# Two stages of a graph kernel: two program blocks, or one over a memory map drawn by hand

## The diff under test

The diff is cut; most of the full one is indentation.

- Both stages run in one program block: each engine goes from its last instruction of stage 1 to its first of stage 2. The places of stage 2's tiles are given by hand, over those of stage 1 that are done with.
- Each expert's weights have one place, used by layer 1 and then layer 2. Layer 2's weights of an expert are asked for when that expert's layer-1 rows are stored; the last pair to arrive (expert 3) is waited for at slot 12 only.
- The rows of the first edge group (`X2[0]`) go where the weights of expert 0 lay, as eight loads of 250 KB, one in each of slots 14 to 21.
- The bits (which edge tile touches which window) and the negated `dst` are made by VectorE in stage 1, at the end of the lists and ahead of `entries_ready`; the row numbers (`iota_w`) by GpSimd in slots 2 to 11.
- Of the zeroing of `SUM`, VectorE now does 6 of 10 parts, ScalarE 4, GpSimd none.
- At the end the rows of `x_mid` come in one load, asked for after the last group but one, and no longer in two, the second after the last group.

```diff
-def experts_block(nc, dram, keep):
+def experts_stage(nc, ctx, dram, keep):
...
+    keep["x2"] = nc.alloc_sbuf_tensor_at("X20", [P, G, D], F32, offset=weight_rows + 3 * 2 * KT * D * 4)
...
-            weights(NE - 1, 0, 0, even_loaded)
+        weights(0, 0)
...
-            weights(NE - 2, 1, 0, odd_loaded)
+        weights(1, 0)
...
-            for e in range(2):
-                weights(e, e, 1, early_loaded)
+        for e in range(2, NE):
+            weights(e, 0)
             for e in range(NE):
                 for t in range(NT):
                     sp.wait_ge(h1_ready, e * NT + t + 1)
                     sp.dma_start(dram["hidden"][...], H1[:, e, t, :]).then_inc(h1_stored, 16)
+            weights(e, 1)
                 if e < 2:
-                    weights(NE - 1 - e, e + 2, 0, (even_loaded, odd_loaded)[e])
                     bias(e, e + 2, 0)
-                else:
-                    weights(5 - e, 5 - e, 1, (even_loaded, odd_loaded)[e - 2])
...
             for j in range(SLOTS):
...
+            if j >= TR + 2 and j < TR + 2 + G:
+                t = j - TR - 2
+                sp.dma_start(keep["x2"][0:EP, t, :], dram["edge_attr"][t * EP:(t + 1) * EP, :]).then_inc(keep["x2_loaded"], 16)
...
+            if 1 < j < NT + 2:                                    # GpSimd, at the end of slot j
+                w = j - 2
+                step(nc.gpsimd.iota(keep["numbers"][:, :], [[1, P]], base=w * P, channel_multiplier=0))
+                step(nc.gpsimd.tensor_copy(keep["iota_w"][:, w * P:(w + 1) * P], keep["numbers"][:, :]))
...
                 step(nc.vector.tensor_copy(WHEREI[:, :, :], WHERE[:, :, :]))
...
+            flags()                                               # makes the bits, negates dst
                 dve.sem_inc(entries_ready, 1)
...
             turn_row(0)                                           # TensorE, ahead of the slots
             pe.wait_ge(dense_read, NE * NT)
-            pe.wait_ge(early_loaded, 64)
-            pe.wait_ge(even_loaded, 96)
-            pe.wait_ge(odd_loaded, 96)
             slots(pe, slot)
...
+                if isinstance(j, int) and j == TR:                # in a slot, ahead of its products
+                    pe.wait_ge(w_loaded[NE - 1], 64)
...
+                for loaded in w_loaded[:NE - 1]:                  # slot 0, behind near() and turn_own()
+                    pe.wait_ge(loaded, 64)
...
-            sp.dma_start(X2[0][0:EP, :, :], dram["edge_attr"][0:G * EP, :].rearrange("(g p) d -> p g d", p=EP)).then_inc(x2_loaded[0], 16)
             sp.wait_ge(x1_loaded[0], 16 * G)
             load(1, 1)
...
-            for behind, tiles in ((NG + 1, slice(0, G)), (NG + 2, slice(G, NT))):
-                sp.wait_ge(products_ready, behind * NC)
-                sp.dma_start(ROW[:, tiles, :], dram["x_mid"][...][:, tiles, :]).then_inc(res_loaded, 16)
+        sp.wait_ge(products_ready, (NG + 1) * NC)
+        sp.dma_start(ROW[:, :, :], dram["x_mid"][...]).then_inc(res_loaded, 16)
...
-        experts_block(nc, dram, keep)
-        messages_block(nc, dram, keep)
+        first = experts_stage(nc, ctx, dram, keep)
+        second = messages_stage(nc, ctx, dram, keep)
+        block = ctx.enter_context(nc.Block())
+
+        @block.sync
+        def _(sp):
+            first[0](sp)
+            second[0](sp)
...
```

More of the change, by code:

```diff
@@ L42 @@
 EXACT = 2048.0
-ZV, ZA = 4, 6
+ZV = 6
 class Chain:
@@ L75, in normalize @@
     for t in range(t0, t0 + nt):
-        ins = nc.vector.tensor_scalar(out[:, t, :], rows[:, t, :], mv[:, t, 0:1], rstd[:, t:t + 1],
+        ins = nc.vector.tensor_scalar(out[:, t - t0, :], rows[:, t, :], mv[:, t, 0:1], rstd[:, t:t + 1],
                                       ALU.subtract, ALU.mult)
@@ L1096, in _ @@
             step(nc.vector.tensor_reduce(packed, spread, AX.X, ALU.add))
-            step(nc.vector.memset(bits, 0))
-            step(nc.vector.tensor_copy(bits[:, :, 0:NT].rearrange("p g w -> p w g"), packed))
-            dve.sem_inc(bits_ready, 1)
-            dve.wait_ge(iota_ready, 1)
-            nc.vector.memset(SUM[:, 1:ZV, :], 0.0).then_inc(sum_zeroed, 1)
-            def load_paths(c):
-                regs = [dve.alloc_register(f"path_off{next(made)}") for _ in range(2 * PC)]
-                dve.load(regs, keep["path"][0:1, c * 2 * PC:(c + 1) * 2 * PC])
-                return [dve.snap(r, True, min_val=0, max_val=D - EXT) for r in regs]
@@ L1131, in _ @@
-            groups(dve, products)
-            def combine(c, first, end):
-                regs = [dve.alloc_register(f"seg_off{c}_{i}") for i in range(first, end)]
-                dve.load(regs, keep["path"][0:1, 2 * PATHS + c * PC + first:2 * PATHS + c * PC + end])
-                off = [dve.snap(r, True, min_val=0, max_val=D - EXT) for r in regs]
-                for j in range(first, end):
-                    p = c * PC + j
-                    for rows in (slice(0, NT // 2), slice(NT // 2, NT)):
-                        seg = ROW[:, rows, bass.ds(off[j - first], EXT)]
-                        step(nc.vector.scalar_tensor_tensor(seg, SUM[:, rows, p * EXT:(p + 1) * EXT], keep["coef"][:, p:p + 1], seg, ALU.mult, ALU.add), running=1)
@@ new lines, in flags @@
+            step(nc.vector.memset(keep["bits"], 0))
+            step(nc.vector.tensor_copy(keep["bits"][:, :, 0:NT].rearrange("p g w -> p w g"), packed))
+            dve.sem_inc(keep["bits_ready"], 1)
+            step(nc.vector.tensor_scalar(keep["dstF"][:, :], keep["dstF"][:, :], -1.0, None, ALU.mult))
+            dve.sem_inc(keep["negated"], 1)
+        dve.sem_inc(oh_free, BLK)
+        done = dve.alloc_register("oh_blocks")
+        dve.reg_mov(done, 0)
+        with dve.Fori(0, NT) as w:
+            lo = dve.value_load(blocks[0:1, 0, bass.ds(w, 1)], min_val=0, max_val=NB - 1)
+            hi = dve.value_load(blocks[0:1, 1, bass.ds(w, 1)], min_val=1, max_val=NB)
+            with dve.Fori(lo, hi) as b:
+                at = dve.snap(done, min_val=0, max_val=NT * NB)
+                for j in range(BLK):
+                    dve.wait_ge(oh_free, at * BLK + j + 1)
+                    nc.vector.tensor_scalar(ohs[0:EP, j, :], iota16[0:EP, :], srcF[:, bass.ds(b * BLK + j, 1)], None, ALU.is_equal)
+                    nc.vector.tensor_scalar(ohd[0:EP, j, :], iota16[0:EP, bass.ds(w * P, P)], keep["dstF"][:, bass.ds(b * BLK + j, 1)], None, ALU.is_equal).then_inc(oh_ready, 1)
+                dve.reg_add(done, done, 1)
@@ new lines, in vector_program @@
+        dve.wait_ge(degrees_read, NT)
+        step(nc.vector.tensor_reduce(maxdeg[:, :], degf, AX.X, ALU.max))
+        nc.vector.tensor_scalar(large[:, :], maxdeg[:, :], EXACT, None, ALU.is_gt).then_inc(large_ready, 1)
+        step(nc.vector.tensor_scalar(INV[:, :], degf, 1.0, None, ALU.max))
+        step(nc.vector.reciprocal(INV[:, :], INV[:, :]))
+        step(nc.vector.tensor_scalar(degf, degf, 1.0, None, ALU.min))
+        step(nc.vector.tensor_tensor(INV[:, :], INV[:, :], degf, ALU.mult))
@@ new lines, in vector_program @@
+        logits()
+        n = 0
+        for t0, nt in SPANS:
+            for k in range(KT):
+                dve.wait_ge(agg_ps, n + 1)
+                nc.vector.tensor_tensor(AGX[:, k, t0 * P:(t0 + nt) * P], ps[:, 4 + n % 4, 0:nt * P], INV[:, t0 * P:(t0 + nt) * P], ALU.mult).then_inc(agg_read, 1)
+                n += 1
+            if t0 == 0:
+                gates()
+        lists()
+        for n in range(NE * NT):
+            dve.wait_ge(dense_ps, n + 1)
+            if n % NT == 0:
+                dve.wait_ge(bias_loaded[n // NT % 2], 16 * (n // NT // 2 + 1))
+            if n > 1:
+                dve.wait_ge(h1_ready, n - 1)
+            nc.vector.tensor_tensor(BIASED1[:, n % 2, :], ps[:, n % 2, :], BB[:, n // NT % 2, :], ALU.add).then_inc(dense_read, 1)
@@ new lines, in vector_program, with low, finish, made_by @@
+        regs = [dve.alloc_register(f"expert_v{i}") for i in range(2)]
+        def low(j, e, s):
+            dve.wait_ge(part_high, j * NT + s + 1)
+            dve.sem_inc(waited_v, 1)
+            nc.vector.tensor_tensor(RL[:, s % RING, :], hidden(e, s), RH[:, s % RING, :].bitcast(F32), ALU.subtract).then_inc(part_low, 1)
+        def finish(rank, j, half):
+            mine = LIST[:, bass.ds(j, 1), :].rearrange("p a c -> p (a c)")
+            row = BASE[:, half, :]
+            at = j * 2 if rank == 0 else (j - TR) * 6 + TR * 2
+            def made_by(n):
+                dve.wait_ge(made, at + n)
+                dve.sem_inc(waited_v, 1)
+            def biased():
+                dve.wait_ge(slot_ps, j + 1)
+                dve.sem_inc(waited_v, 1)
+                dve.wait_ge(slot_bias[half], 8 * (j - half) + 16)
+                dve.sem_inc(waited_v, 1)
+                nc.vector.tensor_tensor(BIASED, ps[:, half, :], BB[:, half, :], ALU.add).then_inc(made, 1)
+            def above():
+                made_by(1)
+                dve.sem_inc(slot_read, 1)
```

(263 more changed lines are left out.)

1742 lines of the change are left out of this document (729 added, 1013 removed).

## What the kernel has to compute

```python
# x [1250,512], src/dst [20000] (dst sorted), edge_attr_512 [20000,512]
gates = softmax(x @ gate_W + gate_b); top_v, top_i = top_k(gates, 2)       # 4 experts
def sage_conv(h, W_l, b_l, W_r):                                           # inv_deg: 1 / in-degree
    return (segment_sum(h[src], dst) * inv_deg) @ W_l + b_l + h @ W_r
for e in range(4):                                                         # stage 1
    h = x
    for l in range(2):
        h = relu(sage_conv(h, Wl[e, l], bl[e, l], Wr[e, l]))
# sum of the two chosen experts' outputs, weighted by their gates
x = layernorm(x + experts)                                                 # "x_mid"
# stage 2: 64 paths (i1, i2, i3) over 16 segments of 32 columns
contrib = coeffs[None, :, None] * x[src].reshape(-1, 16, 32)[:, i1] * edge_attr.reshape(-1, 16, 32)[:, i2]
out = zeros(1250, 512).at[dst].add(zeros(20000, 16, 32).at[:, i3].add(contrib).reshape(-1, 512))
x = layernorm(x + out)
```

## Baseline

| what | value |
|---|---|
| time, median of 3 | 1581.66 us |
| the profiled execution: its time, its span | 1581.1 us, 1579.4 us |
| TensorE busy | 1432.7 us (91% of the span) |
| VectorE, ScalarE, GpSimd busy | 933.1, 500.2, 431.0 us |
| TensorE busy from 880 to 920 us, and its granted clock there | 3.57 of 40 us, 0.50 |
| TensorE busy from 600 to 700 us (slots) and from 1000 to 1500 us (groups) | 99.98 of 100 us, 499.64 of 500 us |
| from issue to landing, median: a write of `x_mid` rows, a gather of `x_mid` rows | 3.0 us, 7.4 us |
| the five steps that make the bits in stage 2, start of the first to the end of the last | 890.94 to 895.78 us |

### Its profile

How to read it: one execution, slowest core, us unless ns; L and a number is a source line. 1 busy time by engine, 2 the same in 40 slices (tenths; PEclk the granted TensorE clock), 3 DMA queues, 4 the chain that set the end, 5 groups by cost and what they waited for, 6 DMA issues and landing times. The chain is left out here.

```text
span 1579.4 us, 26907 instructions
## 1 busy us (share of the span) xinstructions
PE 1432.7 (91%) x6104; PEld 793.1 (50%) x6115; DVE 933.1 (59%) x2471; ACT 500.2 (32%) x1031; POOL 431.0 (27%) x314
## 2 busy tenths in 40 slices
PE   7999899999999699999999159999999999999960
PEld 6988794444444466666565024444444444444420
DVE  7988622111100465666666357877786767667678
ACT  3011220000000455555554112323433634544410
POOL 0000004000000133322322435546455446535200
PEclk7999999999999899999999579999999999999985
DMA  4000233222020444333332344545445444444401
GB/s 140 0 0 0 87 136 135 72 87 100 34 93 34 148 125 129 126 103 125 109 115 98 97 127 137 157 133 159 143 129 149 140 115 147 149 118 128 134 14 65
DMA packets 96777, 167.27 MB, mean 106 GB/s; under 512 B 36379, under 2 KB 36630, under 8 KB 96666
## 3 DMA queue, kind: packets, MB, share of 16 engines
q1 hardware_dynamic: 50970, 90.27, 16.8%
q0 software_dynamic: 45696, 75.84, 16.8%
HBM read 139.83 MB, written 26.07 MB: 105 GB/s over the span
## 5 line engine op out<-in xcount | busy, mean ns | idle before, releaser
L1311 PE MATMUL psb<-PR,S 125*128 125x512 f32 x1352 | 597.2, 601 | 28.6 <-issue 28.2
L1311 PEld LDWEIGHTS psb<-PR,S 125*128 125x128 f32 x1352 | 248.5, 191 | 338.6 <-issue 338.6
L1066 POOL DMA_INDIRECT X<-x_mid,IDX x160 | 289.5, 1809 | 61.0 <-issue 42.6
L1125 DVE TENSOR_TENSOR PR<-X,shared_kept 125x256 f32 x640 | 218.2, 420 | 89.3 <-PE psb L1312 78.9
L1125 DVE TENSOR_TENSOR PR<-X 125x256 f32 x640 | 218.5, 420 | 78.6 <-PE psb L1312 78.6
L653 DVE TENSOR_TENSOR RL<-H,RH 128x512 fp32r<-128x512 f32 x240 | 157.1, 685 | 107.3 <-ACT RH L405 92.7
L915 PE MATMUL ps<-W,shared_kept 128*128 x384 | 176.5, 592 | 1.0 <-ACT shared_kept L424 1.0
L646 DVE TENSOR_TENSOR AG<-ps,BB 128x512 f32<-128x512 f32 x40 | 27.7, 692 | 239.6 <-PE ps L865 239.6
L865 PE MATMUL ps<-W,shared_kept 128*128 128x512 f32 x320 | 142.4, 598 | 0.0
L865 PE MATMUL ps<-W,XT 128*128 128x512 f32 x320 | 140.6, 592 | 0.0
L900 PE MATMUL ps<-RH,ATS 128*128 128x512 f32 x240 | 115.8, 482 | 12.9 <-issue 12.3
(11 more groups left out here) (197 smaller groups left out, 1230.2 us busy)
## 6 DMA issues: line engine op xcount, KB each, us to landing
shared_kept<-in_edge_attr SPq DMA_DIRECT2D x10, 2000.0 KB
X<-in_edge_attr SPq DMA_DIRECT2D x10, 2000.0 KB
hidden<-H SPq DMA_DIRECT2D x40, 256.0 KB, 2.0
W<-in_Wl SPq DMA_DIRECT2D x8, 1024.0 KB, 6.2
W<-in_Wr SPq DMA_DIRECT2D x8, 1024.0 KB, 9.0
BB<-in_bl SPq DMA_DIRECT2D x28, 256.0 KB, 3.6
counts<-X SPq DMA_DIRECT2D x10, 640.0 KB, 3.0
X<-x_mid,IDX POOLq DMA_INDIRECT x160, 7.4
```

The source lines that it names most:

```text
L1066: nc.gpsimd.indirect_dma_start(out=X1[0:EP, half, j, :], out_offset=None, in_=dram["x_mid"], in_offset=bass.IndirectOffsetOnAxis(ap=IDX[0: ...
L1125: ins = nc.vector.tensor_tensor(PR[0:EP, c % 2, :, j * EXT:(j + 1) * EXT], X1[0:EP, half, :, bass.ds(off[j], EXT)], X2[half][0:EP, :, bass ...
L1311: nc.tensor.matmul(bank, onehot, PR[0:EP, c % 2, j, :], start=False, stop=True, skip_group_check=True)
```

## Timing with the edit

Run time went down by 2.2%.

The changed kernel takes 1546.93 us (median of 4 runs, 1543.53 to 1548.92) against 1582.18 us of the kernel before on the same chip: a ratio of 0.9779, 95% interval 0.9763 to 0.9796, or 35 us less. The profiled execution, the fastest of the four, took 1543.53 us with a span of 1541.8 us, so the two traces differ by 37.6 us. Busy times are as before but for GpSimd's (403.2 us, before 431.0 us).

What follows compares the result with a forecast made beforehand. TensorE was taken to bound the slots and edge groups, so gains come only where it stands still: savings of 23, 8 and 4 us less 1 us for bits make 34 us, giving 1547.5 us, between 1541 and 1557.

Steps and rivals of the forecast that it cites:

- Seam: Between stages: chain runs through the gathers, not the edge-row load; TensorE begins at about 905 us, not 927.84; saves 23 us.
- Weights: Start of the slots: TensorE's 12.33 us wait for weights goes, the fetch of first rows remains; about 8 us saved.
- End: At the end: of VectorE's 4.83 us wait for the last x_mid rows, all but loading offsets goes; about 4 us saved.
- Bits: Ahead of the first dense rows: 5 us more of VectorE, of which TensorE should feel about 1 us, a loss.
- Edge loads in the slots delaying the fetches: Slots 14 to 21: row fetches delayed beyond slack, 5.5 us per slot, 44 us, ending about 1591 us; given little chance.

## Looking back

### Why the prediction was right

The forecast was 1547.5 us; 1546.93 us were measured. The main cause is the seam between the stages: with the program boundary and the load of the first edge rows both put back there, the kernel takes 1571.76 us, so 24.8 of the 35 us come from that one place. The rest is at the start of the slots and at the end: with the wait for all weights and the late second load of `x_mid` put back, it takes 1556.12 us, 9.2 us more. The two losses together make 34 us. That the sum came within 0.6 us is in part luck: the seam and the end gave 2.6 us more than forecast and the weights 1.6 us less.

- **Seam, forecast 23 us, found 24.7 us.** The step was that the chain (the work that ended last) ran through the load of edge rows and would then run through the gathers. It does: the trace of the changed kernel has the last gather's landing directly ahead of the products. The forecast put TensorE's first matmul 29.2 us after the last write of `x_mid`; it came after 27.4 us, mainly because the last of the eight gathers landed in 5.43 us and not in the median of all gathers, 7.4 us. The two causes act in a row and both are needed: without the early edge rows 1565.11 us, with them but with the boundary 1555.73 us.
- **Weights, forecast 8 us, found 6.4 us** (the stretch of the slots in the two traces). The step was that TensorE no longer waits there for weights first used twelve slots later, and that the fetch of the first rows is what remains. The wait went from 12.33 to 3.40 us, but the fetch of the second slot's rows then held TensorE up: the turning (transposing) of those rows came 12.07 us after the first sums and not 10.05 us, 1.07 us of it idle.
- **End, forecast 4 us, found 4.9 us.** VectorE's wait of 4.83 us for the last rows of `x_mid` went altogether. The forecast left about 1 us for loading offsets; in the changed trace the combining starts with the end of the last products.
- **Bits (made ahead of the dense rows), forecast 1 us lost, found 0.7 us** there, 0.43 us of it as TensorE's wait for VectorE. What the forecast did not have is that making them ahead gives a little back: with bits and row numbers made at the seam, the seam was 2.5 us longer, 1.55 us of it in GpSimd's issue of the last write (2.55 us and not 1.00 us), beside VectorE's first step of the bits. That kernel took 1548.70 us, so as a whole the making ahead moves the time by less than can be told.
- **Edge loads in the slots delaying the fetches**, the way in which it could have become slower: it did not happen. TensorE was busy for 165.95 of 170 us in the slots with the loads, 165.78 of 170 us before.

One idea, on which the sum does not rest, was half right: that the load of edge rows took 33 us because the gathers ran beside it. With the same load at the seam cut into 112 and 13 partitions the kernel takes 1551.54 us where the uncut one takes 1565.11 us, so its shape has a part. But while the gathers moved next to nothing, the uncut load moved 0.38 MB in 3 us, a pace at which all of it would take some 16 us (an estimate), so the gathers have a part too. A cut load, without being asked for early, would have brought more than half of what the early load brings at the seam (10.9 of 19 us).

### What to carry to other kernels

At a seam between two stages, list all that the first instruction of the second stage waits for and give each its own start and length; the gain of taking one away ends at the next in the list (here, put back alone, 8.6 us for the boundary and 19 us for the load; without both the gathers remain). Before a slow load is moved, look at the share of the DMA engines that it uses while it is alone: the 32.4% of this load, where a cut one beside the gathers came to 66.9%, says that its shape can be mended. A weight that is first used twelve slots later should be the last to arrive, and be waited for there.

### What the runs showed of the hardware

- A load of 2000 KB over 125 partitions used 27.1% of the 16 DMA engines while nearly alone (0.33 MB in the 4 us in which it began; 32.4% in the 3 us from 890 to 893 us); cut into 112 and 13 partitions, 1.98 MB went in 12 us at 66.9%, with the gathers starting beside it (0.94 MB in the 3 us from 877 to 880 us, ahead of their rows). The Trainium skill, page "DMA: Bandwidth & Descriptors", section "Why a DMA increments its semaphore by 16 and not by 1", says that a transfer is spread over the largest number of engines up to 16 that divides its slowest dimension on both sides; for 125 that is 5, and for 112 it is 16. The trace agrees: 5 of 16 would be 31%.
- GpSimd issues a gather in 1.20 us, beside VectorE's memset of 8.59 us too. In the changed kernel one gather took 9.08 us to issue (at 891.38 us), while VectorE made 32 products in a row from two tiles in on-chip memory (888.57 to 899.39 us); with two program blocks again one took 9.09 us in the same place. With the first edge rows loaded at the seam, and bits made ahead, all sixteen gathers were issued ahead of the products, none in over 1.24 us. Not every one is held up: the gather issued at 889.72 us, beside the first of those products, took 1.36 us. In the kernel before, a gather issued while VectorE multiplied for the bits (two inputs in on-chip memory, 1.81 us) took 2.08 us, and with the bits made at the seam the last write of `x_mid` took 2.55 us beside the same step. Slow issues and such products go together in every trace, but no run isolates it; the 9 us issues lie off the chain. The Trainium skill, page "SBUF — State Buffer", section "Who interferes with whom", says that a VectorE instruction with two inputs there contends with a GpSimd instruction that reads there; the page infers that this does not hold up the making of DMA descriptors, and for these gathers the traces, as far as they go, speak against that.
- The boundary between two program blocks cost 8.6 us in the trace and 8.8 us in the kernel's time: 11.87 us from the issue of the last write to GpSimd's next instruction with it, 3.31 us without.
